# A new order of work in the last pair of heads of an attention and feed-forward block

## The edit

In the last pair alone: the last value projection (chunk 5) stands in turn 7 and no more in turn 5, on all three engines that handle it. GpSimd folds the gates of batches 2 and 3 in behind normalisation 3, no more behind 6 and 7; the root of batch 1 stands before normalisation 7, and the last split of feed-forward weights after it. ScalarE takes the layer-norm rows of batch 0 in turn 6 (before: turn 5) and their affine step and rounding at the head of turn 7 (before: the end of turn 6). VectorE adds the last outputs before it inverts the sums, and takes the statistics of batch 1 and the low half of h of batch 0 in turn 7 before the sums are inverted.

```diff
--- before.py
+++ after.py
@@ -44,7 +44,7 @@
 
 
     if last_pair:
-        return ([0], [1], [2], [3], [4], [5], [], [])[i], 0
+        return ([0], [1], [2], [3], [4], [], [], [5])[i], 0
 
     return ([0], [1, 2], [3], [4, 5])[i % 4], (0 if first_pair and i < 4 else 1)
 
@@ -462,15 +462,16 @@
                 pool.wait_ge(outp_ready, B * pair)
                 split_o(pair, base + 2)
                 normalise(n0 + 3, 3)
+                add_gated(2)
+                add_gated(3)
                 normalise(n0 + 4, 4)
                 split_ffn(pair, 1, base + 3)
                 ln2_root(0)
                 normalise(n0 + 5, 5)
+                normalise(n0 + 6, 6)
+                ln2_root(1)
+                normalise(n0 + 7, 7)
                 split_ffn(pair, 2, base + 4)
-                normalise(n0 + 6, 6)
-                add_gated(2)
-                normalise(n0 + 7, 7)
-                add_gated(3)
 
             pair_of_heads(0, True)
             with pool.Fori(1, PAIRS - 1) as pair:
@@ -483,7 +484,6 @@
                 pool.tensor_tensor(gated_slot(1, g), gated[:, g % 2, :], f(gated_slot(0, g)), ALU.subtract)\
                     .then_inc(gated_lo, 1)
 
-            ln2_root(1)
             gated_rest(0)
             gated_rest(1)
             ln2_root(2)
@@ -723,11 +723,13 @@
                     scores(n, c0, i)
                     if i in (4, 6):
                         project_out(B * pair + (i - 4) // 2, n - 2, pair, i)
+                    if i == 7:
+                        chunk(last_chunks + 5, pair, 1, 5)
                     attend(n - 2, c0 if i % 4 > 1 else c0 - CHUNKS, (i - 2) % UNITS)
                     transpose_probs(n - 1, i - 1)
                     if i == 6:
                         transpose_rows(1, 0)
-                    for c in chunks_of(i, False, True)[0]:
+                    for c in chunks_of(i, False, True)[0] if i < 7 else ():
                         chunk(last_chunks + c, pair, 1, c)
                     if i in (0, 2):
                         project_out(B * pair + (i - 4) // 2, n - 2, pair - 1, i)
@@ -912,15 +914,17 @@
                 c_base = 2 * CHUNKS * pair + CHUNKS
                 for i in range(UNITS):
                     n = UNITS * pair + i
+                    if i == 7:
+                        affine(1, 0)
+                        round_h(1, 0)
                     exps(n, i)
-                    if i == 5:
+                    if i == 6:
                         ln2_rows(0)
+                    if i == 7:
+                        chunk_copy(c_base + 5, 1, 5)
                     oT_unit(pair, i - 2)
                     pT_copy(n - 1)
-                    if i == 6:
-                        affine(1, 0)
-                        round_h(1, 0)
-                    for c in chunks_of(i, False, True)[0]:
+                    for c in chunks_of(i, False, True)[0] if i < 7 else ():
                         chunk_copy(c_base + c, 1, c)
 
             pair_of_heads(0, True)
@@ -1168,20 +1172,22 @@
                     dve.wait_ge(pT_ready, n - 1)
                     dve.wait_ge(scores_ready, n + 1)
                     mask_scores(n, i)
+                    if i in (4, 6):
+                        add_last_output((i - 4) // 2)
+                    if i == 7:
+                        ln2_stats(1)
+                        h_lo(1, 0)
                     invert_sums(n, i)
+                    if i == 7:
+                        chunk_rest(c_base + 5, 1, 5)
                     oT_rest(pair, i - 2)
                     pT_rest(n - 1)
-                    if i in (4, 6):
-                        add_last_output((i - 4) // 2)
                     if i == 4:
                         ln2_stats(0)
-                    if i == 7:
-                        h_lo(1, 0)
-                    for c in chunks_of(i, False, True)[0]:
+                    for c in chunks_of(i, False, True)[0] if i < 7 else ():
                         chunk_rest(c_base + c, 1, c)
                     if i in (0, 2):
                         add_output(B * pair + (i - 4) // 2, (i - 4) // 2 % B)
-                ln2_stats(1)
 
             pair_of_heads(0, True)
             with dve.Fori(1, PAIRS - 1) as pair:
```

## What the kernel has to compute

```python
mod = (_silu(c) @ wmod).reshape(4, 6, 1, -1)
sa, ca, ga, sb, cb, gb = (mod[:, j] for j in range(6))
ga = (2 * (ga >= 0) - 1) * maximum(abs(ga), 0.25)        # gb likewise
h = _layernorm(x) * (1 + ca) + sa
x = x + ga * attention(h, Wq, Wk, Wv, Wo)
h = _layernorm(x) * (1 + cb) + sb
x = x + gb * ((silu(h @ w_gate.T) * (h @ w_up.T)) @ w_down.T)
```

## The kernel as it stood

| | before |
|---|---|
| time, median of 3 runs | 399.77 us (399.1 to 400.02) |
| time of the profiled execution | 399.07 us |
| its span | 397.3 us |
| TensorE (PE) busy | 383.4 us, 96% |
| VectorE (DVE) busy | 248.1 us, 62% |
| ScalarE (ACT) busy | 204.7 us, 52% |
| GpSimd (POOL) busy | 197.4 us, 50% |
| PE's share of the chain that ended last | 92% |
| PE busy, granted clock, 277.5 to 308 us | 27.53 of 30.5 us, 0.94 |
| PE busy, granted clock, 308 to 325 us | 12.25 of 17.0 us, 0.80 |
| PE busy, granted clock, 318 to 397 us | 76.06 of 79.0 us, 0.98 |

### One profiled run, no edit

How to read it: one execution, slowest core, us unless ns; L and a number is a source line. 1 busy time by engine, 2 the same in 40 slices (tenths; PEclk the granted TensorE clock), 3 DMA queues, 4 the chain that set the end, 5 groups by cost and what they waited for, 6 DMA issues and landing times.

```text
span 397.3 us, 8613 instructions
## 1 busy us (share of the span) xinstructions
PE 383.4 (96%) x2840; PEld 359.5 (90%) x2840; DVE 248.1 (62%) x750; ACT 204.7 (52%) x548; POOL 197.4 (50%) x314
## 2 busy tenths in 40 slices
PE   7999999999999999999999999999997599999996
PEld 5869998999999999999999999999996499999996
DVE  5857666666666666666666666666675647252543
ACT  3566556555555555556555565555554434343420
POOL 2439772663455356425644643565584726422340
PEclk9999999999999999999999999999998889999999
DMA  7700005103000301030020003010100000000001
GB/s 242 278 1 1 28 19 209 29 2 115 5 26 0 119 0 26 2 117 16 10 97 22 26 0 119 0 26 0 41 0 2 0 2 0 2 28 0 29 2 53
DMA packets 7092, 16.82 MB, mean 42 GB/s; under 512 B 792, under 2 KB 1952, under 8 KB 6944
## 3 DMA queue, kind: packets, MB, share of 16 engines
q1 hardware_dynamic: 7072, 16.56, 12.6%
HBM read 15.50 MB, written 1.06 MB: 42 GB/s over the span
## 4 chain that ended last, share of the span: by engine, by line
PE 92%; DVE 3%; DMA 1%; ACT 1%; POOL 1%; issue 1%; SPq 0%; DVEq 0%
PE bank L203 28%; PE bank L204 28%; PE bank L205 28%; PE bank L600 2%; PE bank L597 2%; PE bank L598 2%; DMA wmod_sb<-in_wmod 1%; PE bank L599 1%; PE bank L515 1%; DVE hT_lo L1007 1%; PE bank L539 1%; PE bank L507 0%; DVE x_all L1097 0%; DVE acc L1094 0%; ACT oT_hi L893 0%
## 5 line engine op out<-in xcount | busy, mean ns | idle before, releaser
L869 ACT ACTIVATE prob<-prob,nmax 128x176 f32<-128x176 f32 (+1 forms) x128 | 59.9, 469 | 84.5 <-DVE nmax L1071 84.5
L311 POOL TENSOR_TENSOR prob<-prob,rinv 128x176 f32<-128x176 f32 x64 | 30.7, 480 | 123.4 <-DVE rinv L1079 123.3
L1085 DVE TENSOR_TENSOR pT_lo<-bank,pT_hi 128x432 fp32r<-128x432 f32 x64 | 38.9, 608 | 28.4 <-ACT pT_hi L875 28.0
L203 PE MATMUL bank<-hT_hi,wqk_hi 128*128 128x512 f32 x124 | 51.8, 417 | 0.4 <-POOL wqk_lo L368 0.4
L1059 DVE TENSOR_TENSOR qkT_lo<-bank,qkT_hi 128x512 fp32r<-128x512 f32 x64 | 43.7, 684 | 8.8 <-ACT qkT_hi L862 8.8
L205 PE MATMUL bank<-hT_hi,wqk_lo 128*128 128x512 f32 x124 | 48.6, 392 | 0.0
L204 PE MATMUL bank<-hT_lo,wqk_hi 128*128 128x512 f32 x124 | 48.5, 391 | 0.0
L875 ACT ACTIVATE pT_hi<-bank 128x432 fp32r<-128x432 f32 x64 | 33.9, 530 | 22.2 <-PE bank L600 22.2
L1071 DVE CUSTOM_DVE_ANT_0 prob<-bank,mask_sb 128x176 f32<-128x176 f32 (+1 forms) x128 | 43.6, 378 | 0.3
L862 ACT ACTIVATE qkT_hi<-bank 128x512 fp32r<-128x512 f32 x64 | 38.0, 595 | 10.3 <-PE bank L205 8.9
L203 PE MATMUL bank<-hT_hi,wffn_hi 128*128 128x256 f32 x128 | 37.8, 296 | 4.6 <-DVE hT_lo L1007 4.6
(11 more groups left out here) (143 smaller groups left out, 1224.4 us busy)
## 6 DMA issues: line engine op xcount, KB each, us to landing
wqk_raw<-in_wattn SPq DMA_DIRECT2D x7, 512.0 KB, 4.5
wffn_raw<-in_wffn SPq DMA_DIRECT2D x8, 384.0 KB, 3.2
wv_raw<-in_wattn SPq DMA_DIRECT2D x8, 256.0 KB, 4.6
wo_raw<-in_wattn SPq DMA_DIRECT2D x8, 256.0 KB, 2.7
wmod_sb<-in_wmod SPq DMA_DIRECT2D x3, 512.0 KB, 6.1
gates_bc<-gates_scratch SPq DMA_DIRECT2D x1, 1024.0 KB, 4.4
out<-acc SPq DMA_DIRECT2D x8, 128.0 KB, 1.9
wqk_raw<-in_wattn SPq DMA_DIRECT2D x2, 256.0 KB, 3.6
```

Source lines behind the costliest of these rows:

```text
L203: pe.matmul(psum, a_hi, b_hi, start=first, stop=False)
L311: pool.tensor_tensor(prob[:, r, 0, 0:REACH], prob[:, r, 0, 0:REACH], rinv[:, r, 0:1].broadcast_to([P, REACH]), ALU.mult)
L869: act.activation(p, p, ACT.Exp, bias=nmax[:, i % 2, t:t + 1], scale=-1.0, accum_out=rsum[:, i % 2, t:t + 1]).then_inc(exp_done, 1)
L1085: dve.tensor_tensor(lo, pT_bank[:, 0:S + REACH], f(hi), ALU.subtract).then_inc(pT_lo, 1)
```

## Expected

TensorE bounds the kernel (96% busy). Loss before 2.9 + 4.6 + 2.3 + 1.3 = 11.1 us, loss after 4.1, gain 7.0: 399.8 - 7.0 = 392.8 us, range 390.8 to 396.4.

## On the chip

New time over old: 0.9835, so faster.

The changed kernel takes 392.94 us (median of 4 runs, 392.27 to 393.23) against 399.44 us before (398.89 to 400.02): ratio 0.9835, 95% interval 0.9814 to 0.9856, that is 6.5 us less.

A forecast was written before the change was run, and what follows sets the result against it.

The forecast's parts named there:

- The loss before: TensorE around the change: waits of 2.9 (turn 6) and 4.6 us (turn 7), slower-clock products 2.3 and 1.3; 11.1 us.
- The new waits: TensorE waits after the change: 1.6 us at turn 4's transpose, 1.5 in turn 6, 1.0 in turn 7; 4.1 us.
- The condition: The 4.1 us loss after holds only if gaps this short leave TensorE's clock high.
- A step that did not add up: Turn 7: the first feed-forward product starts at 310.7 instead of 316.19, 1.0 us after TensorE runs dry.
- The sum by waits and clock: TensorE's path: loss before 11.1 us minus loss after 4.1 us gives a gain of 7.0 us.
- A step that was wrong: ScalarE: the change puts the affine step ahead of its last exponentials; no size of its own given.
- The way to the other side: Clock falls in the first gap, stays low until feed-forward products run dense: 9.5 us more, 402; slower given 0.05.

## Looking back

### Why the prediction was right, and where it was not

**The main cause.** One instruction stood too late and one too early on engines that run in order, and TensorE paid twice, in waits and in clock. VectorE computed the low half of h last in its turn, behind a wait for the exponentials and beside a GpSimd fold, and TensorE waited 4.57 us for it. ScalarE took layer-norm rows ahead of an attention output and so sat on a GpSimd result, and TensorE waited 2.91 us. With the low half of h moved alone the kernel before took 395.22 us, with the rows moved alone 397.9, with both moves and nothing else 392.77, against 399.13 before and 392.94 for the whole change. These two moves alone give as much as the whole change.

**The time.** 392.8 us was predicted and 392.94 measured. That the two agree within 0.2 us is in part luck: the forecast took 7.0 us off a time before of 399.8, and by the medians the gain was 6.5 us off 399.44.

**The loss before, put at 11.1 us.** It was read as two waits of 7.5 us and 3.6 us of products at the lower clock. The path, from the first product of turn 4's output projection to the first product of the last attention, went from 33.02 to 25.93 us: the change gave back 3.61 us of waits and 3.54 us of slow products (24 feed-forward products 5.28 to 2.94 us, 12 of the output projection 2.73 to 1.53). That the clock is a term of its own, and of about that size, was shown by filling both waits of the old order with products whose results nobody reads: the path became 3.7 us shorter and the kernel 2.8 us faster by the medians, though no other engine's order was touched and TensorE did 29 products more. It is no accident of one trace: the mean granted clock of the whole execution was 0.996 in all four runs with the waits filled, and 0.982 to 0.991 in the 20 runs of the kernel before that ran beside the experiments.

**The new waits.** 1.6, 1.5 and 1.0 us were predicted and 1.42, 1.65 and 0.80 measured, in the places foreseen: before the transposes behind normalisations 4 and 5 on GpSimd, and before the first feed-forward product, which waited for the bank of the moved value projection. In all 3.87 us against 4.1. The cause of the second was read wrong. The prediction had the weight split and the root "now stand ahead of normalisation 5"; they stood there before. What is new is that the folds push them: normalisation 5 begins 2.1 us later. The condition, that gaps this short leave the clock high, held: the granted clock was 1.00 from 299 to 320 us, where it had been 0.86 and 0.71.

**A step that did not add up.** The prediction had the first feed-forward product start at 310.7 instead of 316.19, 5.5 us earlier. With the 2.3 us that the feed-forward products behind it save, that makes 7.8 and not the 7.0 it forecast. Measured against the same product of turn 4, the start is 4.6 us earlier (312.83, of an execution that ran 1.27 us late). The error of 0.9 us came in on GpSimd: the two folds took 5.7 and not 5.2 us, and a step of normalisation 5 took 1.01 and not 0.48, so that this normalisation ended at 307.74, or 306.5 less the 1.27, where 305.6 was foreseen. The sum by waits and clock did not need that start, and was the better one.

**A step that was wrong.** The prediction let the affine step be "ahead of ScalarE's last exponentials" by the change. It already stood there. The end of turn 6 and the head of turn 7 are the same place in ScalarE's order, since no projection stands between them; this part of the diff changes nothing.

**The parts that it took to belong together.** It gave the moved value projection a share, and took the early folds as the price of freeing VectorE for the low half of h. They were not needed for that: with both moves alone and the folds left late, the low half took 0.69 us. With the projection put back in turn 5 the changed kernel took 392.47 us, the same: its 1.5 us of products fill one wait or another. With GpSimd's old order the changed kernel took 390.72 us: the low half of h again ran beside a fold (1.59 against 0.66 us), but the waits of 1.42 and 1.65 us for GpSimd were gone. So GpSimd's new order (folds, split and root; not tried one by one) is the one part of the change that seems to cost: 1.5 us of the path and 2.2 us by the medians, though the intervals of the two ratios, 0.9766 to 0.982 and 0.9814 to 0.9856, overlap slightly. Both of its waits came behind the early folds. In the changed kernel TensorE waits for GpSimd where it waited for VectorE.

**The way to the other side.** A clock that falls in the first of the three gaps of 1.0 to 1.6 us and stays low was given as the way to 402 us. The changed kernel showed no sign of it, but with the low half of h moved alone the clock did fall in the midst of the feed-forward products, behind waits of 2.92 and 1.87 us, and cost 1.3 us (4.25 against 2.95). So a fall exists at waits somewhat longer than those foreseen; no run shows one behind gaps of 1.0 to 1.6 us.

### What to carry to other kernels

Where the busiest engine waits, follow the wait back to the engine that releases it, and ask what stands in that engine's own order in front of the instruction; moving that one instruction ahead of a wait of its own may be all that a large reordering gains. Price a wait of TensorE twice, once for its length and once for the products at the lower clock behind it, read from the same products elsewhere at full clock. After a reordering of many parts, put them back one by one: here one changed nothing, one was neutral and one seemed to cost about 2 us.

### What the runs showed of the hardware

VectorE and GpSimd slow each other, but only some instructions do. VectorE's operations with two inputs in SBUF took 0.66 to 0.69 us undisturbed (hT_lo, and the add into x), but 1.74 us beside folds in the kernel before, 1.59 beside a fold with GpSimd's old order, and 1.54 for the add in the changed kernel. GpSimd's fold took 1.73 in place of 1.28 us and a normalisation 1.01 in place of 0.48 in the changed kernel. VectorE's product of a PSUM bank and gates took 0.68 to 0.69 us beside the same folds. The rows of the changed kernel:

```profile
296.88 0.69 DVE L1098 TENSOR_TENSOR acc<-bank,gates_bc 128x512 f32<-128x512 f32 x1 [0.51 <-PE bank L205]
297.61 1.54 DVE L1101 TENSOR_TENSOR x_all<-x_all,acc 128x512 f32<-128x512 f32 x1
...
311.24 0.66 DVE L1011 TENSOR_TENSOR hT_lo<-haff,hT_hi 128x512 fp32r<-128x512 f32 x1
```

The Trainium skill, page "GPSIMD Engine Reference", section 1, Specifications, says that GpSimd's SBUF interfaces are shared with VectorE, with contention where a VectorE instruction has two SBUF inputs. These rows agree; the page gives no size, and here it is a factor of 2.2 to 2.6 for one instruction (1.54 / 0.69 for the add, 1.74 / 0.66 for hT_lo).

The length of a gap did not decide the clock by itself. In the kernel before, a wait of 2.91 us was followed by 12 output projection products in 2.73 us, at the lower clock. With the low half of h moved alone the same wait of 2.92 us was followed by the same products in 1.52 us, at full clock (306.14 to 307.66), and the fall came later, behind a wait of 1.87 us. With both moves a wait of 2.06 us was followed by no fall. In the last pair of heads the clock went to the lower of its two levels (0.50 in the rows, 1.2 GHz) only behind such waits, but what decides which of them it follows is left open by single traces.

The first 20 us had a granted clock of 1.00 in the one traced execution of the kernel before and 0.91 in those of the changed kernel and of all six experiments, which reached turn 4 0.4 to 1.3 us later, in code that is the same. Whether that is chance was not tried. The Trainium skill, page "TensorE: Matmul & The Clock Gate", section "What's actually happening", says that the point at which a kernel's first products come to full clock varies from run to run; one trace for each kernel can't show that.
